# A wider ring of row buffers, register loads of eight, an early start ahead of the value table, and first expert weights fetched from memory

### Which function is being tuned?

```python
probs = softmax(xf @ w_router)                    # 4096 tokens, 8 experts
topk_w, topk_idx = top_k(probs, 2)
h = gelu(einsum('te,ieh->tih', xf, w1) + b1)      # 128 -> 512
out = einsum('tih,ihe->tie', h, w2) + b2          # 512 -> 128
out = sum(out * weights[..., None], axis=1)
x = x + gb * out
```

### What was edited?

The ring of row buffers grows from 16 to 32, in memory freed by earlier phases, and 26 tiles are gathered ahead instead of 12. VectorE loads eight expert numbers into registers at a time. In the first choice, the first weight matrix (128 x 512) of each tile's expert comes by a SyncE transfer from memory, and VectorE copies only the rest (128 x 644). The value table's operands get four buffers instead of two. TensorE takes three transposes, two first products and one second product before the value table.

```diff
-    RING = 16
-    AHEAD = 12
+    RING = 32
+    AHEAD = 26
+    EARLY_TILES = 2
+    READ = 8
+    TKP = (TK + READ - 1) // READ * READ
...
-                  for t in (xB[:, :, :], gad[:, :, :])]
+                  for t in (xB[:, :, :], gad[:, :, :], part(0, 4 * NA).unsqueeze(1), part(4 * NA, 4 * NA).unsqueeze(1))]
...
+        homes = (xbc_flat, x_flat, hq[:, :, :, :].rearrange("p a k t -> p (a k t)"),
+                 gbB[:, :, :].rearrange("p b d -> p (b d)"), woB[:, :, :, :].rearrange("p b k d -> p (b k d)"))
+        xt = [home[:, i * ROW:(i + 1) * ROW] for home in homes for i in range(home.shape[1] // ROW)]
...
@@ SyncE
+            sp.wait_ge(t_tab, 1)
+            for n in range(TK):
+                e = sp.value_load(t_exp[0:1, n:n + 1], min_val=0, max_val=NE - 1)
+                wait(sp, e_h, n - 2)
+                sp.dma_start(wc[:, n % 3, 0:HID], w1[bass.ds(e, 1), :, :].rearrange("e d h -> (e d) h")).then_inc(s_x[n % 3], 16)
@@ VectorE
+            chosen = [dve.alloc_register(f"expert_{i}") for i in range(READ)]
+
             def expert_weights(n):
 
-                e = dve.value_load(t_exp[0:1, n:n + 1], min_val=0, max_val=NE - 1)
+                k, i = n // TK, n % TK
+                if i % READ == 0:
+                    dve.load(chosen, t_exp[0:1, k * TKP + i:k * TKP + i + READ])
+                e = dve.snap(chosen[i % READ], min_val=0, max_val=NE - 1)
                 wait(dve, e_o, n - 2)
                 wait(dve, e_b, n - 2)
-                nc.vector.tensor_copy(wc[:, n % 3, :], wall[:, bass.ds(e, 1), :].rearrange("p e w -> p (e w)")).then_inc(e_w, 1)
+                some = slice(HID if n < TK else 0, WW)
+                nc.vector.tensor_copy(wc[:, n % 3, some], wall[:, bass.ds(e, 1), some].rearrange("p e w -> p (e w)")).then_inc(e_w, 1)
...
-                wait(dve, t_mm2, g - 1)
-                nc.vector.tensor_tensor(valued[g % 2], istile[:, some, :].unsqueeze(2).broadcast_to([P, 8, NV, TK]),
+                nc.vector.tensor_tensor(valued[g], istile[:, some, :].unsqueeze(2).broadcast_to([P, 8, NV, TK]),
...
-            dve.wait_ge(t_mm2, NT // 8)
+            dve.wait_ge(t_mm2, 1)
@@ TensorE
+            def value_table():
+                for i in range(NT):
+                    if i % 8 == 0:
+                        pe.wait_ge(t_val, i // 8 + 1)
+                    mm = nc.tensor.matmul(bank[6][:, 0:NV * TK], isplace[:, i, :], valued[i // 8][:, i % 8, :, :].rearrange(
+                        "p v n -> p (v n)"), start=(i == 0), stop=(i == NT - 1))
+                mm.then_inc(t_mm2, 1)
...
+                    if n < TK:
+                        pe.wait_ge(s_x[n % 3], 16 * (n // 3 + 2))
...
             for i in range(-1, TK + 1):
+                if i == EARLY_TILES:
+                    value_table()
                 experts(0, i)
```

More of the change, by code:

```diff
@@ L215, in build @@
         in_tile = sb("in_tile", [P, TK])
-        t_exp = sb("t_exp", [1, TILES], I32)
+        t_exp = sb("t_exp", [1, TOPK * TKP], I32)
         src_ix = sb("src_ix", [P, TK], U32)
@@ L226, in build @@
         x_flat = x_sb[:, :, :, :].rearrange("p b c d -> p (b c d)")
-        IN_XBC = 2 * NBLK * T // ROW
-        xt = [(xbc_flat if v < IN_XBC else x_flat)[:, (v % IN_XBC) * ROW:(v % IN_XBC + 1) * ROW] for v in range(RING)]
+        homes = (xbc_flat, x_flat, hq[:, :, :, :].rearrange("p a k t -> p (a k t)"),
+                 gbB[:, :, :].rearrange("p b d -> p (b d)"), woB[:, :, :, :].rearrange("p b k d -> p (b k d)"))
+        xt = [home[:, i * ROW:(i + 1) * ROW] for home in homes for i in range(home.shape[1] // ROW)]
+        assert len(xt) == RING
         wc = big[:, :, :].rearrange("p a t -> p (a t)")[:, 0:3 * WW].rearrange("p (i w) -> p i w", w=WW)
@@ L628, in _ @@
             nc.gpsimd.memset(blank[:, :], 0.0).then_inc(s_blank, 1)
+            nc.gpsimd.memset(t_exp[:, :], 0)
             for e in range(NE):
@@ L1081, in experts_of @@
                 after(link(nc.vector.tensor_reduce(in_tile[:, :], spans, AX, ALU.add)))
-                nc.vector.tensor_scalar(t_exp[:, k * TK:(k + 1) * TK], in_tile[0:1, :], float(NE - 1), None, ALU.min
+                nc.vector.tensor_scalar(t_exp[:, k * TKP:k * TKP + TK], in_tile[0:1, :], float(NE - 1), None, ALU.min
                                         ).then_inc(t_tab, 1)
```

### Where does the old version spend its time?

One profiled execution on the slowest core, in us unless ns is written; L12 is line 12 of the kernel. 1 busy time (PEld: TensorE's weight loads), 2 busy tenths in 40 slices (PEclk: granted clock), 3 DMA queues, 4 the chain that ended last, 5 costly groups with the idle time before them and its releaser, 6 DMA issues. The chain is left out here.

```text
span 541.7 us, 10203 instructions
## 1 busy us (share of the span) xinstructions
PE 440.8 (81%) x2717; PEld 345.1 (64%) x2717; DVE 392.2 (72%) x1011; ACT 313.9 (58%) x975; POOL 317.6 (59%) x386
## 2 busy tenths in 40 slices
PE   1399953999999999989847586989899839999993
PEld 1253312576767676767736486878788728888882
DVE  3778266799999999985558686577677616777772
ACT  1056545799999999988644110555555415555551
POOL 0234510499888897989910007577777734665562
PEclk9999996899999999999956977999999969999998
DMA  9991039200110101104002204343443345334200
GB/s 238 306 334 61 0 117 335 76 2 1 59 59 3 58 0 58 58 2 136 21 20 79 77 1 131 103 147 117 127 139 120 135 151 178 115 111 117 60 29 6
DMA packets 44948, 52.63 MB, mean 97 GB/s; under 512 B 4660, under 2 KB 37399, under 8 KB 44900
## 3 DMA queue, kind: packets, MB, share of 16 engines
q1 hardware_dynamic: 36878, 34.93, 20.7%
q0 software_dynamic: 6240, 16.14, 9.4%
q10 hardware_dynamic: 1782, 1.00, 0.7%
HBM read 25.35 MB, written 24.35 MB: 92 GB/s over the span
## 5 line engine op out<-in xcount | busy, mean ns | idle before, releaser
L1401 PE MATMUL bank<-yz,big 128*128 128x128 f32 x624 | 89.6, 288 | 13.4 <-ACT yz L610 7.0
L1401 PEld LDWEIGHTS bank<-yz,big 128*128 128x128 f32 x624 | 77.2, 195 | 28.7 <-issue 20.2
L1128 DVE COPY big<-wall 128x1156 f32 x78 | 59.7, 765 | 45.3 <-issue 44.4
L839 DVE SCALAR_TENSOR_TENSOR big<-bank,cwh,big 128x511 f32<-128x511 f32 (+2 forms) x96 | 71.4, 744 | 10.4 <-ACT big L462 8.1
L615 ACT ACTIVATE M4a<-bank,big 128x128 f32<-128x128 f32 x156 | 44.5, 368 | 39.6 <-PE bank L1401 39.6
L615 ACT ACTIVATE M4b<-bank,big 128x128 f32<-128x128 f32 x156 | 44.5, 369 | 37.7 <-PE bank L1401 36.7
L714 POOL DMA_INDIRECT xbcT<-token_rows,src_ix x27 | 30.5, 1128 | 53.3 <-DVE src_ix L1114 45.3
L730 POOL DMA_INDIRECT out<-xbcT,out_ix x23 | 30.8, 1340 | 31.6 <-DVE xbcT L1174 31.6
L1408 PE MATMUL bank<-big,M4a 128*128 128x128 f32 x312 | 41.4, 276 | 0.6 <-ACT M4a L615 0.6
L1408 PE MATMUL bank<-big,M4b 128*128 128x128 f32 x312 | 41.5, 276 | 0.3 <-ACT M4b L615 0.3
L610 ACT ACTIVATE yz<-bank 128x128 f32<-128x128 f32 x78 | 22.7, 292 | 31.5 <-PE bank L1395 31.5
(11 more groups left out here) (259 smaller groups left out, 1129.5 us busy)
## 6 DMA issues: line engine op xcount, KB each, us to landing
xbcT<-half_summed_rows SPq DMA_DIRECT2D x23, 194.0 KB, 2.8
hq<-hold SPq DMA_DIRECT2D x16, 256.0 KB, 2.4
half_summed_rows<-blank SPq DMA_DIRECT2D x1, 3880.0 KB, 13.8
half_summed_rows<-blank SPq DMA_DIRECT2D x1, 3686.0 KB, 15.4
x_sb<-half_summed_rows SPq DMA_DIRECT2D x16, 194.0 KB, 2.7
x_sb<-x SPq DMA_DIRECT2D x8, 256.0 KB, 6.4
wall<-w SPq DMA_DIRECT2D x1, 2048.0 KB, 9.5
wall<-w SPq DMA_DIRECT2D x4, 512.0 KB, 10.4
```

Of the source, the lines that this page charges most:

```text
L839: ins = nc.vector.scalar_tensor_tensor(out=acc[j][:, t:T], in0=bank[j % 2][:, 0:T - t], scalar=cwh[:, j, KC - 1 - t:KC - t], in1=acc[j][:, ...
L1128: nc.vector.tensor_copy(wc[:, n % 3, :], wall[:, bass.ds(e, 1), :].rearrange("p e w -> p (e w)")).then_inc(e_w, 1)
L1401: mm = nc.tensor.matmul(bank[n % 2][:, k * P:(k + 1) * P], wc[:, n % 3, k * P:(k + 1) * P], xtT[:, n % 2, :], start=True, stop=True)
```

### How long did it take before?

| what | value |
|---|---|
| median time, three runs | 545.15 us |
| profiled execution: its own time, its span | 543.6 us, 541.7 us |
| PE busy | 440.8 us (81%) |
| DVE busy | 392.2 us (72%) |
| ACT busy | 313.9 us (58%) |
| POOL busy | 317.6 us (59%) |
| mean DMA rate | 97 GB/s |

### What was expected?

GpSimd's issuing of gathers and scatters was taken to bound the first choice, TensorE's products the second. 545.15 - 3.7 (ring) - 2.8 (shorter copies) = 538.6 us, range 534.5 to 542.0 us.

### Faster or slower?

Change in run time: -3.2%.

The kernel after took 526.82 us (median of four runs, 526.06 to 529.81), against 545.01 us before: a ratio of 0.968, with a 95% interval of 0.964 to 0.973.

The account below looks back on a forecast made before the run.

Parts of the forecast that it names:

- The second choice, forecast to stay: Second choice's tiles: bound by TensorE's products, so they stay as they are.
- The register loads in the first choice, forecast to be off the path: First choice, VectorE: register loads take about 0.5 us less a tile, off the path since VectorE finishes ahead of GpSimd.
- GpSimd as the bound of the first choice: First choice: GpSimd's issuing of 78 gathers and scatters, 1.43 us an instruction, ends its tiles, not VectorE.
- The gap filled by the wider ring: GpSimd's 3.66 us idle gap, with 13 gathers out, gets filled with gathers; worth 3.7 us.
- The relief of GpSimd by shorter copies: First choice: VectorE copies of 128x644 instead of 128x1156 cut about 40% of GpSimd's 0.15 us excess; counted as 2.8 us.
- Contention by the added 256 KB a tile: SyncE's weight transfers, first choice: stretched to over 6 us, kernel about 551 us; chance of over 0.5% slower 0.07.

### Why was the prediction wrong, and where it was right?

The kernel went from 545.0 to 526.8 us, faster by 18.2 us; 538.6 us had been forecast, a gain of 6.5 us. In the profiled executions the gain was 17.0 us: two parts, less 1.9 us lost ahead of both. The stretch from GpSimd's first gather to its last scatter fell by 12.0 us (113.9 to 101.9 us): taken out of the kernel after one at a time, the shorter VectorE copies were worth 6.8 us there, the wider ring 2.9 us and the register loads of eight 2.5 us. The second choice's tiles fell by 6.8 us (99.1 to 92.3 us), by VectorE's register loads of eight. The forecast had two terms, 3.7 us for the ring and 2.8 us for GpSimd's relief. Both were of the right kind, and a third, the register loads, was missing.

**The second choice, forecast to stay: this step failed.** The prediction called it bound by TensorE's products. It was bound by VectorE, or rather by what VectorE's sequencer does between its instructions. Per tile VectorE loaded one expert number into a register, 0.54 us in which the profile shows the engine idle and names no releaser, then copied 128x1156 weights in 0.76 us, then did four more operations. TensorE started a tile's products right behind the copy, after 0.3 us of idle time that the profile also gives as "issue". In the second choice the chain of waits passed through TensorE, with only 0.1 us of "issue" a tile, and that was probably what was taken for a bound. With loads of eight as the only change to the kernel before, the stretch from the second choice's first transpose to the end fell from 99.1 to 92.0 us and the kernel to 538.6 us. Putting single loads back into the kernel after brought 99.9 us there and 539.8 us in all. So the register loads gave the 6.8 us of the second choice, the largest thing that the forecast missed. The Trainium skill, "DMA: Bandwidth & Descriptors", section "Latency and other measured facts", gives a floor of about 600 ns for a `tensor_load` and says that the compiler unrolls to amortize it; the 0.54 us ahead of each copy are near that figure, a little below it.

**The register loads in the first choice, forecast to be off the path: right alone, wrong in company.** Alone they shortened GpSimd's stretch, from the first gather to the last scatter, by 0.9 us of 113.9 us. In the kernel after, where GpSimd is quicker, taking them away lengthened it by 2.5 us, with GpSimd idle for 0.85 and 1.29 us at its end, until VectorE's results were ready. The last tile's result had been ready 4.3 us ahead of its scatter in the kernel before, and was 1.8 us ahead in the kernel after. An engine off the path comes onto it when the path gets shorter.

**GpSimd as the bound of the first choice: right.** Gathers and scatters followed each other nearly without a pause in the kernel before and after, and the stretch they fill fell from 113.9 to 101.9 us. The chain of the kernel before does not say so: from 345 to 425 us it runs through VectorE's copies and register loads. The bound is seen from the 4.3 us by which the last result was early, and from the 0.9 us that shorter register loads alone brought in this stretch.

**The gap filled by the wider ring, forecast at 3.7 us: right.** GpSimd's idle gap of 3.66 us ahead of its first scatter was gone. With the old ring put back into the kernel after, the stretch was 2.9 us longer. That is less than 3.7 us; the first scatter came 19.9 us after the first gather there, where it had been 21.9 us in the kernel before, probably because the first tiles start ahead of the value table, which no run took out alone.

**The relief of GpSimd by shorter copies, counted at 2.8 us: the right mechanism, too small.** It measured 6.8 us (whole weights copied again in the kernel after: stretch 108.7 instead of 101.9 us, kernel 534.1 us) and 6.2 us alone (107.7 instead of 113.9 us). The mis-sized term took the excess as proportional to the columns copied. The excess itself had been sized well: 0.15 us on some 60 instructions is 9 us, and measured were 0.24 us on 42, some 10 us. But of it only 0.05 us on 46, some 2 us, was left in the kernel after, so that about three quarters went and not 40%. What the traces show is a wait for the end of the copy that is in progress when a GpSimd instruction starts or nears its end. A shorter copy is both less often in the way and sooner over, so the cost falls faster than its length. Cutting the whole copy into two halves, with no column less, brought the stretch from 108.7 to 103.8 us and the kernel from 534.1 to 528.3 us: some three quarters of what the transfers from memory brought, without them (4.9 of 6.8 us of the stretch, 5.8 of 7.3 us of the median). The Trainium skill, "SBUF — State Buffer", section "SBUF: two separate sides", says that VectorE's fp32 copies take a port pair that GpSimd shares, exclusively, and that GpSimd can't write descriptors meanwhile. This case's traces agree that a running copy holds GpSimd up until its end. They disagree where the section has GpSimd, too, hold the pair for a whole instruction: a copy that began 0.05 us after a scatter ran in its usual 0.77 us, and only copies that began some 0.55 to 0.75 us in were stretched, as one at 0.56 us to 1.03 us.

**Contention by the added 256 KB a tile, the feared way to a slower kernel: it happened, but rarely.** From 346 to 427 us DMA moved 252 GB/s in the kernel after, where it had been 127 GB/s (341 to 427 us), and once the chain of the kernel after ran through a weight transfer of 6.14 us, at 372.00 us. TensorE waited only 2.3 us for such transfers in all in the first choice, and TensorE had time to spare there.

### What carries over to other kernels?

Idle time put down to "issue" right ahead of an instruction whose address comes from a register was here the register load; if the engine's tile is otherwise back to back, suspect that engine as the bound, whatever the chain says, and take the load out to test it. Add up each engine's whole cycle per tile, unbusy issue time included, before calling one of them the limit: here 2.26 us of VectorE against the 1.96 us at which TensorE's tiles followed each other once the loads were gone. Where GpSimd's issuing of indirect DMAs bounds a stretch, keep VectorE's copies short or cut them, as here the length of one copy, and not the amount copied, held GpSimd up.

### What did the runs show of the hardware that was not expected?

- A GpSimd indirect DMA instruction (0.94 to 1.02 us undisturbed) was held up by a VectorE copy at two points only, at its start and some 0.9 us in. Held up at the start, it ended 0.8 to 0.9 us after the copy; held up near its end, about 0.12 us after it. The longest held up by a copy of the tiles took 1.57 us.
- A copy that began 0.55 to 0.75 us into such an instruction did not hold it up but was itself stretched: nine of 128x1156 in the kernel with whole weights copied took 0.82 to 1.03 us instead of 0.76 us.
- Two copies of 128x578 back to back, 0.84 us in all, disturbed GpSimd less than one of 128x1156 that took 0.76 us: overlapped instructions took 1.06 us on average instead of 1.15 us.
- Loading eight numbers at once costs VectorE little more than one: single loads stood 0.54 us ahead of every copy, while ahead of the copy behind a load of eight it was idle for 0.62 to 0.98 us. One tile of TensorE's in eight was stretched from 1.96 us to between 2.54 and 2.95 us.
